# Narrowing product with low and high weights side by side: one 512-column product for the high part of the hidden values, partial results in four banks

## The edit

Both parts of the second weights lie in one tensor `w2p`, so that one matmul can stream low and high weights, 512 columns, past the high part of the hidden values. Its result fills a whole bank: columns 0 to 255 take high by low, columns 256 to 511 high by high. A second matmul adds low by high to the latter. The four token tiles of a group so take four banks: the two of `pair[1]` (banks 6 and 7), and the two of `pair[0]`, which are also banks 4 and 5 of the widening. VectorE adds the two parts and the residual in two additions for each half. The order of chunks starts with three of the first tile and three of the second. The last group of the last layer keeps the former `narrow` and `sum2`.

```diff
-        bank = [ctx.enter_context(nc.psum_tensor(f"bank{i}", [P, 512], F32)) for i in range(8)]
+        bank = [ctx.enter_context(nc.psum_tensor(f"bank{i}", [P, 512], F32)) for i in range(4)]
+        pair = [ctx.enter_context(nc.psum_tensor(f"pair{i}", [P, 2, 512], F32)) for i in range(2)]
+        bank += [pair[i // 2][:, i % 2, :] for i in range(4)]
...
-        w2r, w2l = low_part("w2", [P, FC, D])
-        w2h = sb("w2h", [P, FC, D], F32R)
+        low = ExitStack()
+        w2r = allocator(low)("w2r", [P, FC, D])
+        low.close()
+        w2p = sb("w2p", [P, 2, FC, D], F32R)
+        w2l, w2h = w2p[:, 0], w2p[:, 1]
...
+            def narrow_wide(l, n, half):
+
+                if half == 0:
+                    pe.wait_ge(w2_ok, l + 1)
+                order = [(c, 0) for c in range(3)] + [(c, 1) for c in range(3)]
+                for c, k in order + [(c, k) for c in range(3, FC) for k in range(2)]:
+                    if half == 0 and k == 0:
+                        pe.wait_ge(h_split, n * FC + (c + 1))
+                    if half == 0 and c == 0:
+                        pe.wait_ge(h_evac, n * FC + (FC - 1 + k))
+                    ts = slice((2 * half + k) * P, (2 * half + k + 1) * P)
+                    pe.matmul(pair[half][:, k, :], hTh[:, c, ts], w2p[:, :, c, :], start=(c == 0), stop=False, skip_group_check=True)
+                    mm = pe.matmul(pair[half][:, k, D:2 * D], hTl[:, c, ts], w2h[:, c, :], start=False, stop=(c == FC - 1),
+                                   skip_group_check=True)
+                mm.then_inc(z_done, 1)
...
                 ahead1 = not last or u + 1 < NG
+                if before:
+                    pe.wait_ge(s2_ok, n * 4 - 2)
                 widen(l, n)
...
-                if before:
-                    pe.wait_ge(s2_ok, n * 2)
-                narrow(l, n, 0)
+                if not ahead1:
+                    pe.wait_ge(s2_ok, n * 4)
+                    narrow(l, n, 0)
+                else:
+                    narrow_wide(l, n, 0)
...
-                narrow(l, n, 1)
+                if not ahead1:
+                    narrow(l, n, 1)
+                else:
+                    if before:
+                        pe.wait_ge(s2_ok, n * 4)
+                    narrow_wide(l, n, 1)
...
+            def sum2_wide(n, b):
+                dve.wait_ge(xn_ok, n + NG)
+                dve.wait_ge(ares_ok, n + 1)
+                for half in range(2):
+                    at = slice(2 * half, 2 * half + 2)
+                    dve.wait_ge(z_done, n * 2 + (half + 1))
+                    dve.tensor_tensor(s2[:, at, :], pair[half][:, :, D:2 * D], ares[b][:, at, :], ALU.add).then_inc(s2_ok, 1)
+                    dve.wait_ge(s2_ok, n * 4 + (2 * half + 1))
+                    dve.tensor_tensor(s2[:, at, :], pair[half][:, :, 0:D], s2[:, at, :], ALU.add).then_inc(s2_ok, 1)
...
                 if before:
-                    sum2(n - 1, (u - 1) % 2)
+                    sum2_wide(n - 1, (u - 1) % 2)
```

More of the change, by code:

```diff
@@ L725, in with_features @@
                 if i == 4:
-                    pe.wait_ge(s2_ok, NL * NG * 2)
+                    pe.wait_ge(s2_ok, NL * NG * 4 - 2)
                 elif i > 5:
@@ L1587, in norm2 @@
             def norm2(n, g):
-                dve.wait_ge(s2_ok, n * 2 + 2)
+                dve.wait_ge(s2_ok, n * 4 + 4)
                 statistics(n, 1, lambda t: s2[:, t, :], ln2_step)
@@ L1759, in _ @@
             key_exponent(0, 1)
-            dve.wait_ge(s2_ok, n * 2 + 2)
+            dve.wait_ge(s2_ok, n * 4 + 2)
             statistics(n, 1, s2_tile, ln2_step)
```

## What the kernel has to compute

```python
x = emb_table[source]
for i in range(n_blocks):                       # 6
    heads = jnp.einsum('bld,hkd->blhk', x, Wq[i]).reshape(Bx, L, Dm)
    z1 = heads @ Wo[i].T
    a1 = _layernorm(z1 + x, ln1_w[i], ln1_b[i])
    h = jax.nn.relu(a1 @ ff_w1[i].T + ff_b1[i])     # widening: 256 -> 1024
    z2 = h @ ff_w2[i].T + ff_b2[i]                  # narrowing: 1024 -> 256
    x = _layernorm(z2 + a1, ln2_w[i], ln2_b[i])
```

## Where the time went without the edit

| | before |
|---|---|
| median time | 1385.57 us |
| profiled execution, its own time | 1393.13 us |
| its span | 1391.5 us |
| PE busy | 1357.1 us (98%) |
| VectorE (DVE) busy | 1075.4 us (77%) |
| ScalarE (ACT) busy | 736.8 us (53%) |
| GpSimd (POOL) busy | 466.8 us (34%) |
| 200 to 600 us of the span: PE, DVE, ACT busy | 100%, 82%, 63% |
| granted TensorE clock, 200 to 600 us | 1.00 |
| narrowing matmuls (w2h, w2l) | 3 x 768 of 256 columns |
| widening matmuls (w1h, w1l) | 3 x 384 of 512 columns |

### Its profile

How to read it: one execution, slowest core, us unless ns; L and a number is a source line. 1 busy time by engine, 2 the same in 40 slices (tenths; PEclk the granted TensorE clock), 3 DMA queues, 4 the chain that set the end, 5 groups by cost and what they waited for, 6 DMA issues and landing times.

```text
span 1391.5 us, 25852 instructions
## 1 busy us (share of the span) xinstructions
PE 1357.1 (98%) x8557; PEld 1237.4 (89%) x8558; DVE 1075.4 (77%) x2025; ACT 736.8 (53%) x1391; POOL 466.8 (34%) x435
## 2 busy tenths in 40 slices
PE   7899999999999999999999999999999999999996
PEld 6799999999999999999988788888888899999996
DVE  6688878977887887888788886777755477778785
ACT  4466576566655765675633565776743233333332
POOL 6433224322332252235248402334405412222222
PEclk9999999999999999999999999999999999999998
DMA  7413212321321321211023322000072677777783
GB/s 206 166 48 123 97 48 79 116 72 47 123 94 47 123 75 66 100 41 54 9 95 131 137 83 87 23 30 23 8 325 91 228 271 249 248 247 246 245 250 98
DMA packets 46406, 168.73 MB, mean 121 GB/s; under 512 B 7024, under 2 KB 26608, under 8 KB 37776
## 3 DMA queue, kind: packets, MB, share of 16 engines
q1 hardware_dynamic: 30048, 116.75, 23.1%
q0 software_dynamic: 16304, 51.28, 13.0%
HBM read 118.96 MB, written 41.17 MB: 115 GB/s over the span
## 4 chain that ended last, share of the span: by engine, by line
PE 92%; DVE 5%; ACT 1%; issue 1%; DMA 0%; POOLq 0%; DVEq 0%; SPq 0%; ACTq 0%
PE bank L766 26%; PE bank L768 25%; PE bank L767 25%; PE bank L969 4%; PE bank L934 2%; PE bank L1089 2%; PE bank L760 1%; DVE hTl L1595 1%; PE bank L738 1%; PE bank L940 1%; PE bank L960 1%; PE bank L704 1%; PE bank L1108 1%; PE bank L730 1%; PE bank L1036 0%
## 5 line engine op out<-in xcount | busy, mean ns | idle before, releaser
L1595 DVE TENSOR_TENSOR hTl<-hTr,hTh 128x512 fp32r<-128x512 f32 x192 | 209.8, 1117 | 62.5 <-ACT hTh L1197 62.4
L766 PE MATMUL bank<-w2h,hTh 128*128 128x256 f32 x768 | 222.4, 290 | 5.9 <-DVE hTl L1595 5.9
L768 PE MATMUL bank<-w2h,hTl 128*128 128x256 f32 x768 | 217.9, 284 | 0.0
L767 PE MATMUL bank<-w2l,hTh 128*128 128x256 f32 x768 | 217.8, 284 | 0.0
L547 POOL TENSOR_TENSOR ares<-an,rows_mem 128x1024 f32<-128x1024 f32 x24 | 81.9, 3412 | 403.5 <-DVE an L1563 403.5
L1194 ACT ACTIVATE hTr<-bank,colv 128x512 f32<-128x512 f32 x192 | 131.9, 687 | 121.3 <-PE bank L768 120.1
L766 PEld LDWEIGHTS bank<-w2h,hTh 128*128 128x128 f32 x768 | 147.7, 192 | 6.9 <-DVE hTl L1595 6.8
L766 PE MATMUL bank<-aTh,w1h 128*128 128x512 f32 x384 | 149.9, 390 | 0.0
L767 PE MATMUL bank<-aTl,w1h 128*128 128x512 f32 x384 | 149.7, 390 | 0.0
L768 PE MATMUL bank<-aTh,w1l 128*128 128x512 f32 x384 | 149.5, 389 | 0.0
L767 PEld LDWEIGHTS bank<-w2l,hTh 128*128 128x128 f32 x768 | 147.9, 193 | 0.1
(11 more groups left out here) (308 smaller groups left out, 3696.4 us busy)
## 6 DMA issues: line engine op xcount, KB each, us to landing
lo<-wg_lo SPq DMA_DIRECT2D x38, 1408.0 KB, 5.7
px<-in_wgu POOLq DMA_DIRECT2D x22, 448.0 KB, 4.8
wg_hi<-ph POOLq DMA_DIRECT2D x22, 448.0 KB, 2.9
wg_lo<-pl POOLq DMA_DIRECT2D x22, 448.0 KB, 4.3
wgh<-wg_hi SPq DMA_DIRECT2D x7, 1408.0 KB, 15.8
w1r<-in_w1T SPq DMA_DIRECT2D x6, 1024.0 KB, 4.9
w2r<-in_w2T SPq DMA_DIRECT2D x6, 1024.0 KB, 4.9
slots_x<-zero POOLq DMA_DIRECT2D x40, 130.0 KB, 4.9
```

Source lines behind the costliest of these rows:

```text
L766: pe.matmul(dst, wh, xh, start=first, stop=False, skip_group_check=shared)
L767: pe.matmul(dst, wh, xl, start=False, stop=False, skip_group_check=shared)
L768: return pe.matmul(dst, wl, xh, start=False, stop=last, skip_group_check=shared)
L1595: dve.tensor_tensor(part, whole, high_part, ALU.subtract).then_inc(ok, 1)
```

## Expected

The prediction took TensorE to set the pace in the six layers, with VectorE busy about 83%. It summed 9.6 - 5.6 - 0.9 = 3.1 us of win to 1382.3 us, range 1378 to 1388.

## On the chip

Change in run time: +0.74%.

The changed kernel takes 1396.87 us (median of four runs, 1395.98 to 1398.22) against 1385.05 us for the kernel before beside it (four runs, 1384.12 to 1386.03): 11.8 us slower, a ratio of 1.0074 with a 95% interval of 1.0044 to 1.0105.

A forecast was written before the change was run, and what follows sets the result against it.

The forecast's parts named there:

- The fixed part of a matmul: Narrowing products: merging two of three saves 0.013 us per instruction, 0.42 us a group, 9.6 us over 23 groups.
- low parts of the hidden values that come late in one group of four: Narrowing: the last low part comes 0.15 us late for the faster order, costing some 0.9 us more.
- The layer boundaries: Widening behind each fourth group: TensorE waits 1.13 us for the half sum at five boundaries, 5.6 us in all.
- the count of places where the sums are late: Before each next widening: sums late only at five layer boundaries; in three groups of four they end 2.5 us ahead, free.
- The clock was taken as 1.00 throughout: TensorE in the six layers: matmuls run back to back at a granted clock of 1.00.
- 9.6 of win less 6.5: Whole layers: 9.6 us won by merging, less 5.6 at boundaries and 0.9 for late low parts: 3.1 us.
- The rival given in the prediction: Layers: added VectorE work and late low parts lose 0.6 us net in each of 23 groups, about 1390 us; slower 0.15.

The follow-up runs named there:

- the traced run with the short first group: Kernel before with the 512-column product only in the first layer's first group; traced span 1381.3 us, median 1385.52 us, ratio 0.9997 against the kernel before.

## Looking back

### Why the prediction was wrong

The forecast was 1382.3 us, a little faster, and the kernel came out at 1396.87 against 1385.05. The main cause is one wait of 5.07 us in the last layer, with a low clock behind it, 6.9 us in all. The steps of the forecast, one by one:

**The fixed part of a matmul was sized right, what a group keeps of it less so.** It was read as 0.013 us a matmul, 0.42 us a group, less 0.9 us in all for low parts of the hidden values that come late in one group of four. Measured: 0.41 us in the third group of each layer, but 0.25 us in the first two of each layer. In the second one the first half of the narrowing kept its 5.83 us, as it catches up with the last low part, where it fell to 5.63 in the third. In the first one the widening behind the boundary took 0.1 us longer; why is not shown. Taking the 512-column product apart again, with all waits kept, made the layers 4.70 us longer, so that is what the merging won there. In the Trainium skill, "TensorE: Matmul & The Clock Gate", section "Wait — 56ns, not 53.3ns?", gives the fixed cost as some 2.5 ns a matmul with the clock up; the traces show 0.120 and 0.227 us for 256 and 512 columns, so 0.107 us for 256 columns and 13 ns a matmul besides; here the measurement decides.

**The layer boundaries were sized about right.** A wait of 1.13 us at each of five was forecast, 0.71 us net; the boundary group became 0.85 us longer, 4.25 us in all. With the former three matmuls and one addition put back there and in the last layer's third group alone, those boundary groups took 27.07 us again, as before.

**The step that failed is the count of places where the sums are late: "five layer boundaries", and all else free or small.** The last layer was left out. The merged sums lie in the banks that the next widening writes, so TensorE can't begin it before VectorE has read the first half of them. Between the last layer's third and fourth group VectorE norms the first finished tokens, 3.7 us, before it reaches the sums. In the kernel before, those sums begin at 666.09 us, 3.46 us after the widening had begun at 662.63, as its trace shows. TensorE now waits 5.07 us there. That is the main cause of the loss: the group became 4.93 us longer. One wait for the half sums ahead of each widening, put into the kernel before with nothing else changed, made TensorE idle 4.13 us in that place and the layers 6.6 us longer. With the sums moved ahead of that norm in the changed kernel, the wait fell to 1.38 us and the layers became 3.74 us shorter.

**The clock was taken as 1.00 throughout.** After the 5.07 us of idling the 512-column matmuls ran 0.43 us apart, at 1.2 GHz, and the stretch behind the last widening took 29.69 us instead of 27.73: 1.96 us more. A wait on TensorE has a second price when it is long enough for the clock to fall; the five waits of about 0.9 us at the boundaries had none (granted clock 1.00).

**The sum.** 4.93 + 1.96 + 4.25 - 4.79 = 6.35 us more from the second widening to the key product, the first behind the layers, where 3.1 us less were forecast (9.6 of win less 6.5). The measured difference is 11.8 us. No trace shows the remaining 5.4 us: in the two traces the rest of the program is 2.85 us shorter after, as the traced execution of before was a long one. Outside the layers the granted clock varies from run to run for the kernel before too. The four runs of the kernel before in that comparison were all at 1384 to 1386 us, as its runs with a mean clock of 0.995 to 0.997 are; in a later batch of 31 its mean was 1389.7 us. Against that mean the changed kernel (mean 1397.0 us) is 7.3 us slower, close to the 6.35 of the layers; but this compares two batches, so it is a hint and not a proof. Two slips in the forecast's own sums are small beside all this: 1385.57 less 3.1 is 1382.5 and not 1382.3, and VectorE is busy 82% from 200 to 600 us and not 83%.

**What stays open.** Whether chance alone made that comparison uneven. With the merged product in most groups only 2 of 47 runs had a mean clock of 0.995 or more, in the kernel before 44 of 84, with the product taken apart again 6 of 11, and with only the first group merged 5 of 11. The threshold matters somewhat: at 0.994 or more it is 8 of 47 against 46 of 84. By span times (1 - mean clock), an estimate, kernels with most groups merged lose 2.4 to 4.7 us more to the clock than the kernel before beside them. The kernel before with the one wait added, which idles 4.1 us in the last layer and merges nothing, loses only 0.5 us more, so the waits don't explain it. So the merging seems to cost granted clock, and that costs much of what it wins: a kernel that merges only where its sums are free has layers 4.8 us shorter than the kernel before and a median 2.9 us above it, and one that also leaves the first group out can't be told from it (ratio 0.9975 to 1.0026). By which way the merging would do this is not shown. The traces have their low clock elsewhere: all are at 1.00 from 60 to 600 us, merged or not, and below it from 40 to 60 us (nine of ten traces), from 780 to 800 us (all ten) and from 1000 to 1040 us (six, among them both of the kernel before). Of the runs at a mean clock of 0.995 or more only two were traced, neither of them of the kernel before.

The rival given in the prediction, that the added vector work delays each of 23 groups, is refuted: with the second addition left out, ordinary groups took 26.8 to 26.9 us as with it, and only the boundaries (27.91 to 27.28 us) and the last layer gained. Its own sum was loose too: 0.6 us net in each of 23 groups would be 13.8 us and end at 1399 us; 1390 comes out only if the 9.6 us of win are taken off once more.

### What to carry to other kernels

When two stages come to share a bank, the new wait must be checked at every place in the program where the stages meet, above all in peeled first and last iterations, where extra work often sits just ahead of what is now waited for; one look at the start of the freeing instruction against the start of the waiting one is enough. Merging two matmuls into one that streams the columns of both wins only the fixed part, 13 ns each here, so a single wait of 5 us undoes some 380 of them. Waits of TensorE of about 1 us cost what they last, one of 4 to 5 us cost 1.5 to 2 us more through the clock.

### What the runs showed of the hardware

VectorE and GpSimd slow each other, and 7 us of the first group seem to hang on how their instructions meet. In the traced run with the short first group GpSimd was done with its earlier additions and waited for VectorE to write `an` (the normed tokens), and both then began within 0.3 us; from the timelines of DVE and POOL of that kernel:

```profile
40.34 1.90 DVE L1598 TENSOR_SCALAR an<-bank,mv,rs 128x256 f32<-128x256 f32 x4
42.16 2.48 DVE L1640 TENSOR_TENSOR hTl<-hTr,hTh 128x512 fp32r<-128x512 f32 x4
```

```profile
42.43 5.61 POOL L552 TENSOR_TENSOR ares<-an,rows_mem 128x1024 f32<-128x1024 f32 x1 [1.13 <-DVE an L1598]
```

and of the kernel before, where GpSimd was still busy with an earlier addition when the low parts began:

```profile
40.73 8.24 DVE L1595 TENSOR_TENSOR hTl<-hTr,hTh 128x512 fp32r<-128x512 f32 x4
```

```profile
38.41 2.63 POOL L552 TENSOR_TENSOR ares<-ares,rows_mem 128x1024 f32<-128x1024 f32 x1 [0.18 <-POOL ares L547]
...
42.69 2.35 POOL L547 TENSOR_TENSOR ares<-an,rows_mem 128x1024 f32<-128x1024 f32 x1
```

In the one, four low parts take 2.48 us and GpSimd's addition 5.61; in the other, they take 8.24 and 2.35. The eight other traces, with first groups of 35.0 to 36.3 us, look like the latter: each has an earlier addition of GpSimd running as the low parts begin. Which instruction starts first is not the whole rule: in the kernel before, one low part began at 41.52 us, when GpSimd was issuing DMAs and 1.17 us ahead of its addition at 42.69, and took 4.08 us all the same. TensorE waits for the low parts (0.92, 3.03 and 1.35 us in the kernel before, 1.16 us once in the other), and the clock falls in the kernel before and stays up in the short one (0.83 and 1.00 from 40 to 60 us). What sets the order was not tested. In the Trainium skill, the page "GPSIMD Engine Reference", section "Specifications", says that GpSimd shares its SBUF interfaces with VectorE and contends with VectorE's instructions that have two SBUF inputs, as these low parts have; these rows agree.
